# Routing product on GpSimd, second tile's load moved up, table loads of ScalarE moved

## The edit

In `attention0`, SyncE issues the load of tile 1 ahead of the constants, and the store of rope part 1 behind them. ScalarE makes the two sine tables of part 1 no longer ahead of the first iteration but inside it, after the transposed probabilities of the first pair; only the absolute value stays where it was. In `route0`, the product of mask and place number goes from VectorE to GpSimd, with a semaphore of its own that TensorE waits for, and the low parts of pieces 13 and 15 go from TensorE and ScalarE to VectorE (piece 17 was there already). In `experts0`, ScalarE runs a Silu of one column at the start.

```diff
@@ -391,10 +391,10 @@
             load(0, first=True)
             load_res(0)
             split.load(sp, QKV, ALL)
-            rope.store(sp, 1)
+            load(1)
             for tile, src in constants:
                 sp.dma_start(tile[:, :], src).then_inc(const_done, 16)
-            load(1)
+            rope.store(sp, 1)
             sp.wait_ge(rope.stored, 32)
             load(2)
             for c in range(TABLED + 1):
@@ -1153,13 +1153,13 @@
             values(0, 1)
             split.high_only(act, ALL - 2, ALL)
             moved_rq(0)
-            rope.sines(act, 1)
+            rope.sizes(act, 1)
             act.wait_ge(const_in, 16 * 9)
             act.activation(tgate[:, :], gate[:, 0:1], ACT.Tanh).then_inc(ac_const, 1)
             act.wait_ge(ac_const, 1)
 
             act.activation(tgate[:, :], tgate[:, :], ACT.Copy, scale=1.0 / WSCALE).then_inc(ac_const, 1)
-            iteration(1, 0, None)
+            iteration(1, 0, None, 1)
             for c in range(TABLED):
                 part = c // EVERY + 2
                 iteration(c + 2, c + 1, c, part if c % EVERY == 3 and part < len(rope.parts) else None,
@@ -1202,7 +1202,7 @@
 class TurnedSplit(WeightSplit):
 
 
-    FROM = 16
+    FROM = 12
 
     def by_dve(self, n):
         return n > self.FROM and n % 2 == 1
@@ -1265,8 +1265,8 @@
         rest = [ctx.enter_context(nc.psum_tensor(f"r0_rest{k}", [P, 1024], F32)) for k in range(2)]
         scaled = sb("r0_scaled", [P, P])
         minus = sb("r0_minus", [P, P], F16)
-        dv_step, dv_hot, pe_count, dv_pick, pe_pick, ac_const, pe_rest, dv_low, dv_mask = map(
-            sem, ("dv_step", "dv_hot", "pe_count", "dv_pick", "pe_pick", "ac_const", "pe_rest", "dv_low", "dv_mask"))
+        dv_step, dv_hot, pe_count, dv_pick, pe_pick, ac_const, pe_rest, dv_low, dv_mask, po_token = map(
+            sem, ("dv_step", "dv_hot", "pe_count", "dv_pick", "pe_pick", "ac_const", "pe_rest", "dv_low", "dv_mask", "po_token"))
         HOT, DIFF, INDEX = 1, 2, 3
         CONST, EXP = 2, 3
         split = TurnedSplit(nc, ctx, "split_b", weights, 6)
@@ -1325,8 +1325,6 @@
                 dve.tensor_tensor(here[:, k, :, :], count16[:, :].unsqueeze(1).broadcast_to([P, 4, P]),
                                   place16[:, part].unsqueeze(2).broadcast_to([P, 4, P]), ALU.is_equal)
                 dve.wait_ge(dv_mask, r + 1)
-                dve.tensor_tensor(token[:, k, :, 0, :], mask[:, k, :, :], within16[:, :].unsqueeze(2).broadcast_to([P, 4, J]),
-                                  ALU.mult)
                 dve.tensor_scalar(token[:, k, :, 1, :], mask[:, k, :, :], float(4 * (r % (NT // 4))), None,
                                   ALU.mult).then_inc(dv_pick, 1)
 
@@ -1349,6 +1347,10 @@
 
         @block.gpsimd
         def _(pool):
+            for r in range(R):
+                pool.wait_ge(dv_mask, r + 1)
+                pool.tensor_tensor(token[:, r % DEEP, :, 0, :], mask[:, r % DEEP, :, :],
+                                   within16[:, :].unsqueeze(2).broadcast_to([P, 4, J]), ALU.mult).then_inc(po_token, 1)
             pool.wait_ge(dv_hot, INDEX)
             for k in range(len(rows_in)):
                 pool.indirect_dma_start(rows[:, k, :], None, y1, bass.IndirectOffsetOnAxis(ap=index[:, k:k + 1], axis=0)
@@ -1402,6 +1404,7 @@
             def pick(r):
 
                 pe.wait_ge(dv_pick, r + 1)
+                pe.wait_ge(po_token, r + 1)
                 for q in range(4):
                     i = pe.matmul(table[:, 0:2 * J], here[:, r % DEEP, q, :],
                                   token[:, r % DEEP, q, :, :].rearrange("p h j -> p (h j)"), start=r == 0 and q == 0,
@@ -1606,6 +1609,7 @@
                     act.wait_ge(later.landed, later.LOADED)
                     act.activation(parts[part][1], stage[part][:, :], ACT.Copy, scale=WSCALE).then_inc(ac_part, 1)
 
+            act.activation(silu[:, 0, 0:1], ident[:, 0:1], ACT.Silu)
             high_x(0, 0)
             walk(act, step)
```

## The computation

```python
x = x + tanh(g_xattn[0]) * L0_xattn(layernorm(x), ctx)    # 16 heads of 128, 4 KV heads, RMS norm, rope, softmax
x = x + tanh(g_ffn[0])   * L0_ffn(layernorm(x))           # 8 experts, top 2, silu(h0) * h1
x = x + tanh(g_xattn[1]) * L1_xattn(layernorm(x), ctx)    # 16 heads of 16
x = x + tanh(g_ffn[1])   * L1_ffn(layernorm(x))           # 12 experts, top 2, with a capacity

# L0_ffn
gate_logits = einsum('bsd,de->bse', x, gate_kernel)
top_k_weights, top_k_indices = top_k(gate_logits, 2)
h0, h1 = einsum('bsd,edm->bsem', x, w0), einsum('bsd,edm->bsem', x, w1)
out = einsum('bse,bsem,emd->bsd', combine, silu(h0) * h1, wo)
```

## The kernel as it stood

| | before |
|---|---|
| median of 3 runs | 1761.61 us (1759.73 to 1762.81) |
| profiled execution, own time | 1762.04 us |
| its span | 1760.2 us |
| TensorE / VectorE / ScalarE / GpSimd busy | 94% / 71% / 61% / 52% |
| TensorE busy, 50 to 60 us and 60 to 70 us | 0.17 us and 1.78 us |
| TensorE busy, 70 to 110 us | 38.58 of 40 us |
| TensorE busy, 1000 to 1030 us | 28.47 of 30 us |
| product of mask and place number (VectorE, L1328) | 16 of 451 ns |
| a round of routing on VectorE, start to start | 1.49 us |
| low part on VectorE (L1225) | 1.22 us |

### One profiled run, no edit

The page is one execution under the profiler, slowest core; times in us unless marked ns, Lnnn a source line. Parts: engine busy times, 40 slices in busy tenths (PEclk is TensorE's granted clock), DMA queues, the critical chain, the costliest instruction groups (busy, mean ns, idle before and its releaser), DMA issues. The chain is left out here.

```text
span 1760.2 us, 45093 instructions
## 1 busy us (share of the span) xinstructions
PE 1653.5 (94%) x13598; PEld 1224.6 (70%) x13598; DVE 1246.8 (71%) x2625; ACT 1079.3 (61%) x3185; POOL 910.0 (52%) x1272
## 2 busy tenths in 40 slices
PE   4599999999999999999998789999999699999799
PEld 1377777777777777777776446666666588888477
DVE  5588787887878787777776855444444588887766
ACT  4577777778777776777776653333332476777343
POOL 4478686777676676767673012222220476675100
PEclk9799999999999999999999899999999799999899
DMA  4201021110101010111120541111111111111011
GB/s 148 55 21 39 20 63 30 53 34 25 53 23 39 19 39 20 38 31 28 36 93 16 182 129 60 59 58 59 59 58 43 55 56 53 45 54 31 1 37 61
DMA packets 108661, 89.01 MB, mean 51 GB/s; under 512 B 48128, under 2 KB 99008, under 8 KB 108576
## 3 DMA queue, kind: packets, MB, share of 16 engines
q1 hardware_dynamic: 102096, 70.20, 13.5%
q0 software_dynamic: 6480, 17.70, 3.4%
HBM read 61.77 MB, written 26.08 MB: 50 GB/s over the span
## 5 line engine op out<-in xcount | busy, mean ns | idle before, releaser
L1056 ACT ACTIVATE score<-score,nb,rqT 128x128 f32<-128x128 f32 x512 | 223.8, 447 | 0.0
L570 PE MATMUL proj<-shared_hi,kv_hi 128*128 128x512 f16 x512 | 197.0, 385 | 12.7 <-ACT proj L1021 7.1
L570 PE MATMUL proj<-shared_lo,kv_hi 128*128 128x512 f16 x512 | 197.0, 385 | 0.0
L570 PE MATMUL proj<-shared_hi,kv_lo 128*128 128x512 f16 x512 | 196.9, 385 | 0.0
L1491 POOL DMA_INDIRECT e_rows<-y,index x67 | 63.3, 945 | 243.4 <-PE e_turn_x L1521 243.4
L469 POOL TENSOR_TENSOR q<-q 128x512 f32<-128x512 f32 x128 | 159.1, 1275 | 23.6 <-DVE q L834 23.6
L873 DVE TENSOR_TENSOR attnT_lo<-outp,attnT_hi 128x512 f16<-128x512 f32 x128 | 87.8, 686 | 95.7 <-ACT attnT_hi L1070 95.7
L1597 ACT ACTIVATE e_iThi<-e_turn_i 128x512 f16<-128x512 f32 x71 | 42.4, 597 | 166.0 <-PE e_turn_i L1529 166.0
L685 PE MATMUL outp<-shared_hi,attnT_hi 128*128 128x256 f16 x512 | 139.9, 273 | 1.7 <-DVE attnT_lo L873 1.4
L685 PE MATMUL outp<-shared_lo,attnT_hi 128*128 128x256 f16 x512 | 139.6, 273 | 0.0
L685 PE MATMUL outp<-shared_hi,attnT_lo 128*128 128x256 f16 x512 | 139.6, 273 | 0.0
(11 more groups left out here) (334 smaller groups left out, 5142.2 us busy)
## 6 DMA issues: line engine op xcount, KB each, us to landing
sorted<-e_result SPq DMA_DIRECT2D x71, 128.0 KB, 1.7
raw<-rope_tables SPq DMA_DIRECT2D x192, 32.0 KB, 2.0
split_b_stage<-in_e_w SPq DMA_DIRECT2D x10, 512.0 KB, 4.8
xt<-in_x SPq DMA_DIRECT2D x32, 128.0 KB, 2.3
ctx<-in_ctxT SPq DMA_DIRECT2D x32, 128.0 KB, 2.2
xres<-in_x SPq DMA_DIRECT2D x32, 128.0 KB, 2.2
y<-yn SPq DMA_DIRECT2D x32, 128.0 KB, 1.8
split_b_stage<-in_e_wo SPq DMA_DIRECT2D x8, 512.0 KB, 3.8
```

The source lines that it names most:

```text
L570: i = pe.matmul(out, left(c, a), right(c, b), start=(n == 0), stop=(n == len(steps) - 1))
L1056: i = act.activation(part, part, ACT.Exp, bias=nb[:, w % 2, m:m + 1], scale=rqT[:, w // 2, pair:pair + 1], accum_out=es[:, w % 2, m:m + 1])
```

## Measured

The kernel needs nearly the same time, 0.48% less.

| | before | after |
|---|---|---|
| median | 1760.17 us (1759.72 to 1762.81, 5 runs) | 1751.97 us (1750.12 to 1757.71, 5 runs) |
| ratio | | 0.9952, 95% interval 0.9941 to 0.9963 |
| span of the profiled execution | 1760.2 us | 1748.6 us |
| own time of the profiled execution | 1762.04 us | 1750.44 us |

The kernel became 8.2 us faster.

A forecast was written before the change was run, and what follows sets the result against it. The prediction took TensorE to bound the attention pipeline and pace the routing rounds. It summed 1761.6 - 9.7 (attention) - 3.5 (routing) = 1748.4 us, range 1743.5 to 1753.5, faster 0.95.

The forecast's parts named there:

- one term too small: Attention, hand-over from tile 0 to tile 1: projection 12.2 us earlier, less 2.5 us for sines and table loads, net 9.7 us.
- one of the wrong sign: Routing: the experts' first transpose, at 1033.33 us before, was expected 3.5 us earlier.
- tile 1's load: Hand-over to tile 1: load moved up, data ready by about 40 us, projection near 59.2 us, 12.2 us earlier.
- The charge for the sines: Tile 1's iteration: ScalarE's sines and two further 1.28 us table loads, partly in front of the squares, cost 2.5 us.
- the product taken from VectorE: Routing rounds: moving the product off VectorE gives about 0.8 us alone, since TensorE sets the pace.
- set the pace of the rounds: Routing rounds: TensorE sets the pace, with 2.97 us of work per pair of rounds against VectorE's 2.98.
- The strongest way to end slower: Routing: GpSimd's product, against VectorE on the same mask, takes 3 us a round; kernel some 1772 us; slower overall 0.02.
- two remainders fewer on TensorE: Routing end: removes the stretch from 1025.30 us; VectorE's low part skips a 4.61 us wait, makes two more 1.2 us parts.
- The Silu table: Start of the experts: its load lay in ScalarE's wait for TensorE, so loading it early gains nothing.

## Looking back

### Why the prediction was right, and where it was not

The time lies in the forecast range (1751.97 us against 1748.4, range 1743.5 to 1753.5), but it got there with one term too small and one of the wrong sign. At the experts' first transpose 13.2 us were forecast and 11.8 us came, because 3.2 us too little in the attention and 4.6 us too much in the routing nearly cancelled; that the sum came out so close is luck. The spans of the profiled executions differ by 11.6 us too; the medians differ by 8.2, as the runs scatter.

**Main cause: tile 1's data no longer hold up the pipeline.** The prediction said that SyncE issues tile 1's load only behind a store that waits for ScalarE, and that this ends TensorE's idle stretch. That was right. The load now goes out at 26.25 us instead of 60.02, the projection was forecast at 59.2 us and starts at 59.11 (71.42 before). With only the load moved up and the sines moved into tile 1's iteration, and the routing and the experts left as they were, the kernel took 1749.68 us against 1760.58, no slower than with everything (1751.97 us). The load is the greater part: with the whole change but the sines back ahead of the iteration, the stretch from ScalarE's absolute value ahead of tile 1's statistics to the first stored rows was 43.30 us, against 53.39 before and 41.28 with the sines moved too, so 10.1 of 12.1 us are the load's.

**The charge for the sines was mis-sized.** 2.5 us were charged for the two sines and two table loads of 1.28 us inside tile 1's iteration. They cost nothing: from tile 1's statistics to the first store it is 38.33 us with them and 38.38 us with the sines put back ahead. In the kernel before, ScalarE waited 5.68 us for VectorE at that place, behind the transposed probabilities, and the Sin table and both sines now take 3.4 us there. The reload for the exponentials falls in the same iteration and shows no price either. Moving them gives the full 2.0 us that they had taken ahead of the statistics. So the gain at the end of attention was 12.9 us, not 9.7; 0.8 us of it lies ahead of the absolute value, whose start scatters by 2.9 us among traces, and isn't shown to be the change's.

**The routing was forecast 3.5 us shorter and became 1.1 us longer** (57.08 to 58.20 us from the last normalised rows to the experts' first transpose). From the first mask on, where the work differs, it is 2.0 us longer (36.95 to 38.99 us); the stretch ahead was 0.9 us shorter by scatter. Two steps failed.

The first: "the product taken from VectorE gives about 0.8 us alone". GpSimd's product takes 1.05 us, and in each round VectorE's scaling of the mask, which took 0.23 us, now takes 0.69: it ends 0.09 us after the product. The round grew from 1.49 to 1.59 us and the stretch from the first mask to the index from 27.37 to 28.80 us. With the product back on VectorE it was 27.37 us. With VectorE making both products while GpSimd did the same operation on a tile that VectorE does not use, the scaling again took 0.69 us: this scaling and GpSimd's operation exclude each other, whatever the data. This fits the rule of the Trainium skill, SBUF — State Buffer, section "Who interferes with whom": a tensor_scalar in a mode that uses both of VectorE's ports needs the port pair that GpSimd also works through, whoever comes first keeps it for the whole instruction, and the other waits. By that rule a scaling in such a mode would end just behind the product, and the trace agrees (984.15 and 984.24 us). The comparison of two tiles did not lengthen (679 ns with GpSimd busy, 684 before), but it starts 0.16 us ahead of the product, so this doesn't show whether it could be held. The prediction also let TensorE set the pace of the rounds, from 2.97 us a pair against VectorE's 2.98; these two figures don't tell which engine leads, and in the kernel before TensorE waited 1.0 us in all for VectorE there. The strongest way to end slower had named this hold-up, at twice a round's length; the true price was a tenth of a microsecond a round.

The second: "two remainders fewer on TensorE take away the last stretch". They did take it away, TensorE stood idle for 8.75 us ahead of the experts' first transpose, and it was worth nothing. The prediction looked at the engine that ended last and not at the one just behind it. After the change VectorE is done at 1017.18 us, GpSimd's last gather of rows at 1018.32 us, and the experts' first transpose starts 3.24 us behind that gather. In the kernel before, the four gathers, which start when the index is made, ended at 1029.27 us: counted the same way they were good for a transpose at 1032.5 us, and it came at 1033.33. So some 0.8 us was all there was to win. Then VectorE's three low parts in a row beside the gathers lengthened them (1.22, 1.38, 1.96, 0.95 us against 1.22, 0.95, 0.95, 0.95), which cost 1.4 us, and the stretch from the index to the transpose grew from 9.58 to 10.19 us. With the two low parts put back on TensorE and ScalarE the gathers were short again, and that stretch was 9.42 us. Which resource the low parts and the gathers share was not tried.

**The Silu table** was forecast at nothing, and is nothing: from the experts' first transpose to the first Silu it is 4.52 us in both traces (1033.33 to 1037.85, 1021.56 to 1026.08).

### What to carry to other kernels

In this kernel a load issued in program order behind a store came as late as what the store waited for (60.02 us, 26.25 once it stood ahead); look in a software pipeline's first iterations for loads that stand behind something they don't need. Here the lead of 12.9 us at the first stored rows was still 12.9 us at the last of 32 tiles. Before work is moved to an idle GpSimd, look which of VectorE's instructions run beside it: here the short scaling was held for the whole product, and the round became longer although VectorE had less to do. And before the engine that ends a stage is relieved, work out when the next chain would end it, here the gathers 0.8 us behind.

### What the runs showed of the hardware

The runs of one and the same changed kernel differ by up to 7.6 us, and the granted clock suggests a reason. Mean busy times in 10 us stretches between attention and routing of the second layer (us, busy time and number of PE, PEld, DVE, ACT, POOL, granted clock, DMA share, GB/s), first with the whole change, then with the product back on VectorE, which leaves the second layer as it was:

```profile
...
1350.00:1360.00 10.00, 1.47 (x12) 1.10 (x12) 4.71 (x17) 0.20 (x1) 3.59 (x10) 0.78 0.19 58
1360.00:1370.00 10.00, 2.39 (x19) 2.02 (x20) 3.73 (x12) 0.38 (x1) 4.21 (x6) 0.50 0.16 44
1370.00:1380.00 10.00, 8.46 (x101) 7.37 (x99) 5.56 (x14) 5.45 (x13) 5.29 (x9) 0.52 0.22 63
1380.00:1390.00 10.00, 9.81 (x171) 8.53 (x170) 5.56 (x17) 7.15 (x20) 5.29 (x7) 1.00 0.18 51
...
```

```profile
...
1350.00:1360.00 10.00, 1.39 (x12) 1.00 (x11) 4.91 (x16) 0.20 (x1) 3.59 (x10) 0.72 0.21 62
1360.00:1370.00 10.00, 2.77 (x22) 2.40 (x23) 3.44 (x11) 0.38 (x1) 4.59 (x6) 0.50 0.14 43
1370.00:1380.00 10.00, 8.46 (x97) 7.37 (x96) 5.72 (x14) 5.83 (x14) 4.91 (x9) 0.50 0.18 55
1380.00:1390.00 10.00, 10.00 (x110) 8.89 (x109) 3.64 (x10) 4.06 (x12) 3.40 (x5) 0.50 0.14 41
1390.00:1400.00 10.00, 10.00 (x140) 8.19 (x140) 5.92 (x17) 6.65 (x19) 4.22 (x7) 0.91 0.14 41
...
```

TensorE has little to do in 1350 to 1370 us in both, and its clock falls to half (1.2 GHz). It comes back to full (2.4 GHz) at about 1380 us in the one execution (mean 0.52 in 1370 to 1380, then 1.00) and only at about 1392 us in the other (0.50 until 1390, then 0.91), with the same instructions to do. Why it came back later is open. From the experts' first transpose to the end the second takes 1752.7 - 1022.15 = 730.6 us, the first 1748.6 - 1021.56 = 727.0. The slowest run of the whole change fits the same reading: its span of 1755.8 us at a mean clock of 0.972 lacks 49.2 us of full clock, the profiled one (1748.6 us at 0.976) 42.0, and the difference of 7.2 us is that of the spans. With clocks of three digits each shortfall is good to about 0.9 us, so this agrees but proves nothing by itself. So a change that is worth 1 to 2 us in one stage can't be read from the totals here, only from the stage.
